# The scan's output y kept in a paired channel order in memory, in a two-layer kernel

### Which function is being tuned?

```python
x = L0_attn_x                                   # (2, 4096, 512), float32
xn = layernorm(x)
x = x + L0_attn(xn) + L0_ffn(xn)
xn = layernorm(x)
x = x + L1_attn(xn) + L1_ffn(xn)

def L0_attn(x):
    x1 = x @ w1_w.T + w1_b
    x_conv = silu(depthwise_conv(x1, conv_w))   # three taps, over the sequence
    x_ssm = ssm(x_conv, A, B_ssm, C_ssm, D_ssm) # h = h*sigmoid(A) + x_t*B; y = <h, C> + D*x_t; 16 states a channel
    v = silu(x @ v1_w.T + v1_b)                 # the gate
    return x_ssm * v @ w2_w.T + w2_b            # the second weight

# L0_ffn: a linear layer on 6-bit quantised x and weight; L1_attn: linear attention with
# residual and layer norm; L1_ffn: token mix, sigmoid gate, squared relu
```

### What was edited?

The store of a y tile writes one run of 128 rows of 512 numbers (each row one channel and position) instead of two runs of 64 rows that lie 64 rows apart. In memory the channels of y are thus in the order of the tiles. The host permutes the output channels of the gate's weight and of its bias, so that v comes out in the same order, and the input channels of the second weight.

```diff
@@ phase_scan
     z_of = scr["z"].rearrange("(o c) r n -> o (c r) n", c=OCTET)
-    y_of = scr["y"].rearrange("(p k i e) m n -> p i k (e m) n", k=2, i=2, e=EIGHTHS)
+    y_of = scr["y"].rearrange("(o c) m n -> o (c m) n", c=OCTET)
@@ phase_scan, scalar
         def store(o):
             act.wait_ge(y_done, o + 1)
-            act.dma_start(y_of[o // 2, o % 2], yo[o % Y][:, :]).then_inc(y_stored[o % Y], 16)
+            act.dma_start(y_of[o], yo[o % Y][:, :]).then_inc(y_stored[o % Y], 16)
@@ kernel (host)
+    paired = np.arange(512).reshape(OCT // 2, 2, 2, OCTET // 2).transpose(0, 2, 1, 3).reshape(-1)
     laid = {name: a for name, a in raw.items() if name not in PACKED}
     for name in TURNED:
-        laid[name] = raw[name].T.reshape(KT, P, 512).transpose(1, 0, 2)
-    laid["cols"] = np.concatenate([per_partition(raw[n]) for n in COLUMNS]
+        turned = raw[name].T
+        if name == "L0_attn_v1_w":
+            turned = turned[:, paired]
+        if name == "L0_attn_w2_w":
+            turned = turned[paired]
+        laid[name] = turned.reshape(KT, P, 512).transpose(1, 0, 2)
+    laid["cols"] = np.concatenate([per_partition(raw[n][paired] if n == "L0_attn_v1_b" else raw[n]) for n in COLUMNS]
                                   + [per_partition(raw["L0_attn_conv_w"])], axis=1)
```

### What does the profiler show before the change?

One profiled execution on the slowest core, in us unless ns is written; L12 is line 12 of the kernel. 1 busy time (PEld: TensorE's weight loads), 2 busy tenths in 40 slices (PEclk: granted clock), 3 DMA queues, 4 the chain that ended last, 5 costly groups with the idle time before them and its releaser, 6 DMA issues.

```text
span 2281.4 us, 27703 instructions
## 1 busy us (share of the span) xinstructions
PE 2065.9 (91%) x9243; PEld 1594.3 (70%) x9243; DVE 1431.8 (63%) x2869; ACT 1093.1 (48%) x1843; POOL 759.4 (33%) x778
## 2 busy tenths in 40 slices
PE   9999997545445699999999999999999999999998
PEld 6888884111111478888888888888888888888887
DVE  6998863322322366666666666657777667776676
ACT  4555554101211255555555555575545555455543
POOL 1011111111111234444434444414454444544445
PEclk9999999667776799999999999999999999999999
DMA  5666745333233344444435444352212222122210
GB/s 200 242 222 209 222 152 171 104 111 124 92 97 100 100 140 130 139 130 139 130 109 164 126 140 126 110 185 93 66 65 79 88 93 65 65 84 92 85 37 38
DMA packets 214591, 277.38 MB, mean 122 GB/s; under 512 B 46897, under 2 KB 145457, under 8 KB 211889
## 3 DMA queue, kind: packets, MB, share of 16 engines
q1 hardware_dynamic: 202080, 251.83, 33.8%
q10 hardware_dynamic: 12368, 23.79, 2.9%
HBM read 169.53 MB, written 101.83 MB: 119 GB/s over the span
## 4 chain that ended last, share of the span: by engine, by line
PE 76%; ACTq 13%; ACT 3%; DMA 3%; DVE 2%; issue 1%; POOL 1%; SPq 0%; POOLq 0%; DVEq 0%
PE bank L105 21%; PE bank L107 21%; PE bank L106 21%; ACTq L869 9%; PE bank L1591 7%; ACTq L892 3%; PE bank L2135 3%; ACT c_y L865 2%; PE bank L1553 1%; DMA scr_y<-c_y 1%; ACTq L90 1%; PE bank L923 1%; PE bank L944 0%; DMA bv_row<-in_L_attn_bv 0%; ACTq L882 0%
## 5 line engine op out<-in xcount | busy, mean ns | idle before, releaser
L923 PE MATMUL bank<-c_z,c_toep 64*64 64x512 f32 x256 | 58.9, 1008 | 176.4 <-ACT c_y L865 176.4
L105 PE MATMUL bank<-e_ring,e_w_hi 128*128 128x512 f32 x512 | 200.7, 392 | 0.0
L106 PE MATMUL bank<-e_ring,e_w_hi 128*128 128x512 f32 x512 | 199.3, 389 | 0.0
L107 PE MATMUL bank<-e_ring,e_w_lo 128*128 128x512 f32 x512 | 199.2, 389 | 0.0
L796 DVE TENSOR_TENSOR_SCAN c_state<-decay,bank 128x255 f32<-128x255 f32 x128 | 79.6, 668 | 182.8 <-PE bank L944 177.7
L1591 PE MATMUL bank<-d_kh,d_nat 128*128 128x512 f32 x768 | 192.0, 399 | 1.1 <-issue 1.1
L865 ACT ACTIVATE c_y<-bank 128x512 f32<-128x512 f32 x64 | 38.0, 594 | 276.1 <-issue 160.5
L1855 POOL TENSOR_TENSOR e_x<-e_x,e_beta 128x512 f32<-128x512 f32 x64 | 91.5, 1451 | 217.5 <-ACT e_y L1898 217.5
L1591 PEld LDWEIGHTS bank<-d_kh,d_nat 128*128 128x128 f32 x768 | 139.7, 188 | 29.0 <-issue 1.3
L1909 ACT ACTIVATE e_kr<-bank 128x512 f32<-128x512 f32 x64 | 38.0, 593 | 243.8 <-PE bank L107 243.8
L923 PEld LDWEIGHTS bank<-c_z,c_toep 64*64 64x64 f32 x256 | 9.4, 187 | 206.2 <-ACT c_y L865 205.0
(11 more groups left out here) (215 smaller groups left out, 6255.8 us busy)
## 6 DMA issues: line engine op xcount, KB each, us to landing
scr_v<-b_vt SPq DMA_DIRECT2D x64, 256.0 KB, 2.7
scr_z<-b_zt SPq DMA_DIRECT2D x64, 256.0 KB, 2.1
c_z<-scr_z SPq DMA_DIRECT2D x64, 256.0 KB, 5.7
scr_y<-c_y ACTq DMA_DIRECT2D x64, 256.0 KB
d_x<-in_L_attn_x SPq DMA_DIRECT2D x64, 256.0 KB, 5.3
d_v<-scr_v SPq DMA_DIRECT2D x32, 512.0 KB, 5.7
scr_x<-d_x SPq DMA_DIRECT2D x64, 256.0 KB, 3.2
scr_xnt<-d_xt SPq DMA_DIRECT2D x32, 512.0 KB, 4.2
```

Of the source, the lines that this page charges most:

```text
L105: eng.matmul(out, lhs[hi], rhs[hi], start=first, stop=False, skip_group_check=onto)
L106: eng.matmul(out, lhs[hi], rhs[lo], start=False, stop=False, skip_group_check=onto)
L107: return eng.matmul(out, lhs[lo], rhs[hi], start=False, stop=last, skip_group_check=onto)
L923: yield pe.matmul(bank[i][k * HALF:(k + 1) * HALF, :], tables[o % TABS][rows, :, :].rearrange("p e s -> p (e s)"), zo[o % Z][rows, :], sta ...
```

### How long did it take before?

| what | value |
|---|---|
| time, median of 3 | 2282.05 us (2277.57 to 2284.62) |
| profiled execution, its own time | 2283.17 us |
| its span | 2281.4 us |
| TensorE busy | 2065.9 us, 91% |
| VectorE busy | 1431.8 us, 63% |
| ScalarE busy | 1093.1 us, 48% |
| GpSimd busy | 759.4 us, 33% |
| mean granted TensorE clock | 0.948 of full speed |
| DMA, mean over the span | 122 GB/s |

### Did it help?

Run time went down by 10.0%.

The changed kernel takes 2052.34 us (median of 4, 2049.62 to 2056.72) against 2281.82 us for the kernel before: ratio 0.8998, 95% interval 0.8976 to 0.9019, so 10.0% faster. The profiled execution spans 2054.9 us against 2281.4 us, 226.5 us less.

The account below looks back on a forecast made before the run. The prediction took ScalarE's blocked issue of the y store, not TensorE, to bound the scan. Savings of 180 us on pairs and 8 at the tail, less 11 for crowding, made 177, giving 2105 us, range 2080 to 2145.

Parts of the forecast that it names:

- The old store uses two DMA engines: Scan's y store (L869): outermost dimension two read as two engines; its queue fills 12.8% of sixteen engines' time at 52 GB/s.
- The issue of the store held ScalarE and through it TensorE: Scan, 380 to 772 us: ScalarE's y-store issue is 52.9% of the wait chain, so ScalarE empties the bank late.
- The layout costs nothing elsewhere: Layout changes are made on the host and cost nothing on the chip; the stages after the scan stay as they were.
- A pair takes 5.8 us afterwards: Scan's 32 pairs: 11.4 us each falls to 5.8, from 4.95 at the start plus some lower-clock matmuls; 180 us go.
- 11 us given back to crowding: Scan: the mix's preparation, quantising and DMA traffic crowd into half the time, costing 11 us of the gain.
- 8 us at the tail: Scan's end: last store lands 17 us after issue; about 8 us of that goes, the mix's first products filling the rest.
- 177 us of the forecast: Whole kernel: total predicted saving, 180 + 8 - 11 = 177 us, giving 2105 us.
- The strongest way in which it could have been slower: Scan: store queue drains at one rate whatever the shape, all-engine stores delay z loads; about 2295 us; slower given 0.02.

### Why was the prediction right in its mechanism and wrong in its size?

The main cause: the old store of a y tile reached only two of the sixteen DMA engines, since its outermost dimension was 2. Where almost only stores ran, they moved 52 GB/s, which is 5.0 us for the 256 KB of one store. With the weight pieces that ScalarE issues between them, the scan was held at 5.9 us an octet (373.8 us from the first to the last store, 63 steps). The new store, with an outermost dimension of 128, uses all sixteen, and the scan takes 160.3 us. With the outermost dimension set to 4 the kernel took 2121.7 us and with 8 it took 2069.4 us, between the 2281.8 us of 2 and the 2052.3 us of 128, although these stores had more gaps in memory than the old one. With the old order in memory kept, and each tile stored by two issues of one run of 64 rows each, the kernel took 2059.0 us. So the order of the channels gives at most the remaining 7 us, and the doubled issues lie in the same 7 us.

The steps of the prediction, one by one:

- **The old store uses two DMA engines: right.** Its queue showed 12.8% of sixteen engines' time where it worked almost alone. Beyond the number of packets that all the kernels have in common, its queue had 2 for each tile, against 4, 8 and 16 for outermost dimensions of 4, 8 and 128. The Trainium skill, DMA: Bandwidth & Descriptors, section "Why a DMA increments its semaphore by 16 and not by 1", states that the number of engines is the largest number up to 16 that divides the slowest dimension of both sides, and that each engine taking part posts one increment. By that rule the stores here would use 2, 4, 8 and 16 engines, and the packets agree.
- **The issue of the store held ScalarE and through it TensorE: right.** TensorE's products had stood idle for 176.4 us of the scan until ScalarE had copied; this is 3.7 us now. The issue fell from a median 4310 ns to 326 ns, and weight pieces behind the stores, issued in about 6 us each before, take 0.35 us each. The copy's 155.4 us of waiting for the store went to nothing. That the queue was full is inferred from the long issues.
- **The layout costs nothing elsewhere: right.** From the last store to the end the kernel is 13.4 us shorter. From one and the same group of products near the end of the mix (at 1507.96 us before, 1281.47 us after) to the end both kernels take 773.4 us. From the last load of y to that group it is 738.2 us instead of 736.2; before, more of the mix's products had already run while that load was waited for.
- **A pair takes 5.8 us afterwards: wrong, it takes 5.0.** This is the first step that failed, the mis-sized term of the sum. The sum took a pair of 4.95 us from the start of the old scan and added 0.85 us for products at the lower clock. From 380 us to the end of TensorE's last product of the scan, at 539.9 us, the 32 pairs took 159.9 us, 5.0 each: 26 us less than 186 us. The lower clock did not stay. While TensorE was busy 188.8 us in 366 us, its mean granted clock was 0.72 of full speed, between the levels of 1.2 and 2.4 GHz, and a product took 298 ns on average; busy 81% of the time it was granted 0.96, and a product took 202 ns. The group of eight within-chunk products took 1.84 us or more in 26 of 31 pairs before, and 1.09 us or less in 28 of 31 now. The stretch of the scan fell from 366 to 158 us for about the same 630 products: 147 us of this are idle time of TensorE, and 61 us are busy time, in which the products ran at the higher clock. That 4.95 us lies so near to the measured 5.0 is luck. In that early pair ScalarE already stood 2.00 us behind its own issues before it could copy, and the same pair takes 3.84 us in the changed kernel; the average of 5.0 us, for its part, holds waits for z loads, which that early pair did not have.
- **11 us given back to crowding: the crowding came, but a term of its own beside the price of a pair was too much.** DMA went from 106 to 250 GB/s. The load of z that is issued right behind the first three loads of the mix landed after 9.4 us, and TensorE stood idle 7.0 us for it:

```profile
515.40 1.23 SPq L1107 DMA_DIRECT2D d_v<-scr_v  x2
516.68 0.91 SPq L731 DMA_DIRECT2D c_z<-scr_z  x1
...
DMA to landing us min/median/max: 9.4/9.4/9.4
...
526.15 1.99 PE L923 MATMUL bank<-c_z,c_into 64*64 64x512 f32 x8 [7.00 <-issue]
```

In the kernel before, the same load landed after 16.3 us and cost nothing, as TensorE came to its products only at 717.08 us, 3.5 us after it had landed. At 510.34 us TensorE waited another 2.2 us for VectorE, which had itself waited for a transposing transfer of the mix. These 9 us, like all other waits for z loads, are inside the 159.9 us of the 32 pairs, so that nothing is to be given back beyond them.

- **8 us at the tail: too small, it is 20 us.** Between TensorE's last product of the scan and the end there were 1535.1 us (746.3 to 2281.4) and now there are 1515.0 us (539.9 to 2054.9). Before, 17 us passed between the issue of the last store, at 754.35 us, and its landing, and TensorE was idle 16.2 of the 28 us from 746 to 774 us. Now the last load of y is issued 2.1 us after the last store, and TensorE is idle 1.3 of the 19 us from 541 to 560 us. These 15 us of idle time are most of the 20; the rest was not traced.

So 177 us of the forecast, and 26 + 11 + 12 us of the three misses, give the 226 us that the two profiles show.

The strongest way in which it could have been slower was that stores on all engines hold up the z loads. On the whole they did not: z loads landed in a median 5.3 us, against 5.7 before. What changed is that TensorE no longer comes late to them. In the scan its weight loads waited for them for 23.8 us in 13 pieces, before for 1.6 us in one, and its products stood idle for 30.4 us in all, for whatever reason. This is small against the 213 us won in the scan.

### What carries over to other kernels?

Look at the outermost dimension of both sides of a DMA that is issued often: here 128 and 64 were fine, 8 cost 17 us, 4 cost 69 us and 2 cost 229 us. The sign in a profile is a queue whose share of sixteen engines stands at 2/16, 12.5%, where it works alone, while its issues take several us each; the cheapest cure may be to split the transfer into one issue per run, which here gave 223 of the 229 us with no change of layout. And when a wait is taken away from in front of TensorE, price what is behind it at the clock that a busy stretch shows, and start from a stretch that is free of the wait. Look also for transfers that land late but are waited for by nobody: the z load of 16.3 us cost nothing before, and one of 9.4 us at the same place cost 7.0 us afterwards.

### What did the runs show of the hardware?

- A small outermost dimension has two different signs. With two engines ScalarE's issue itself took 4.3 us in the median; with four it took 0.53 us, and the delay showed as landing times of some 13 us and as waits for a free tile. A short issue is thus no proof that a store spreads well. What fills in the queue, and when it begins to hold the issuing engine, these runs do not show.
- Parts of a transfer that follow each other in memory did not act as separate parts here: written as 2, 4 or 8 parts, the store kept its 13264 packets, its 326 ns of issue and its time.
- The issue alone is 326 ns with one run, 503 ns in the median with two stores of half a tile, 526 ns with four runs, 587 ns with eight.
